# Self-attention's row scores spread over four units, the maxima turned one unit later

## The diff under test

The twelve scores jobs lie three to a unit in units 2 to 5, where they lay four to a unit in units 2 to 4. The maxima job, which needs all of them, is in unit 6 in place of unit 5, and stands last there, as it did in unit 5. The number of jobs and the work of each are as they were.

```diff
--- before.py
+++ after.py
@@ -569,11 +569,11 @@
         jobs.append((("turn", "output")[u - 2], range(TT)))
     if u in (3, 5, 7):
         jobs.append(("sums", (u - 3) // 2))
-    if not last and 2 <= u <= 4:
-        jobs += [("scores", a) for a in range(4 * (u - 2), 4 * (u - 1))]
+    if not last and 2 <= u <= 5:
+        jobs += [("scores", a) for a in range(3 * (u - 2), 3 * (u - 1))]
     if u >= 5:
         jobs += [("context values", c) for c in ([0], [1, 2], [3])[u - 5]]
-    if not last and u == 5:
+    if not last and u == 6:
         jobs.append(("maxima", 0))
     return jobs
```

## The computation

```python
x = x + attn(layernorm(x))            # 8 sequences, causal, 16 heads
x = x + xattn(layernorm(x), ctx, log(weights))
x = x + moe(layernorm(x))

# attn, the stage that the change acts in
scores = jnp.einsum('bhqd,bhkd->bhqk', q, k) / jnp.sqrt(D_K)
scores = jnp.where(causal, scores, -jnp.inf)
attn = jax.nn.softmax(scores, axis=-1)
out = jnp.einsum('bhqk,bhkd->bhqd', attn, v)
```

## Where the time went without the edit

| | |
|---|---|
| time, median of 3 runs | 1018.71 us (1018.1 to 1021.01) |
| profiled execution | 1018.33 us |
| its span | 1016.5 us |
| TensorE busy | 918.7 us, 90% |
| VectorE busy | 806.7 us, 79% |
| ScalarE busy | 595.1 us, 59% |
| GpSimd busy | 160.3 us, 16% |

### Profiler output for the unedited kernel

How to read it: one execution, slowest core, us unless ns; L and a number is a source line. 1 busy time by engine, 2 the same in 40 slices (tenths; PEclk the granted TensorE clock), 3 DMA queues, 4 the chain that set the end, 5 groups by cost and what they waited for, 6 DMA issues and landing times. The chain is left out here.

```text
span 1016.5 us, 25464 instructions
## 1 busy us (share of the span) xinstructions
PE 918.7 (90%) x8720; PEld 451.8 (44%) x8720; DVE 806.7 (79%) x1738; ACT 595.1 (59%) x697; POOL 160.3 (16%) x231
## 2 busy tenths in 40 slices
PE   2749989999469999999999999999999997999998
PEld 1325555555212333333333333333333324888887
DVE  7955666665769999999999999999999933755555
ACT  2414444445404777887878878888788796422221
POOL 8555222233200000000000000000000003200000
PEclk9978999999758999999999999999999997999999
DMA  5370766668843323242424242414142200000000
GB/s 162 124 202 20 223 231 228 229 231 261 223 151 126 77 44 68 54 76 44 74 43 78 40 76 42 78 39 78 39 78 39 41 2 2 1 11 1 10 10 10
DMA packets 55049, 90.68 MB, mean 89 GB/s; under 512 B 8288, under 2 KB 39264, under 8 KB 54616
## 3 DMA queue, kind: packets, MB, share of 16 engines
q1 hardware_dynamic: 55000, 90.04, 34.0%
HBM read 50.46 MB, written 37.98 MB: 87 GB/s over the span
## 5 line engine op out<-in xcount | busy, mean ns | idle before, releaser
L1273 ACT ACTIVATE x_probs<-S 128x1024 f32<-128x1024 f32 (+1 forms) x416 | 423.6, 1026 | 137.4 <-PE S L1200 126.9
L1312 DVE TENSOR_REDUCE x_pmax<-ring 128x1 f32<-128x512 f32 x768 | 474.0, 681 | 21.7 <-PE ring L1149 18.5
L1176 PE MATMUL U<-x_probs,x_v 128*9 128x256 f32 (+1 forms) x3328 | 258.4, 383 | 0.8 <-ACT x_u L1264 0.4
L1149 PE MATMUL ring<-x_k,x_q 51*128 51x512 bf16 x768 | 211.0, 394 | 21.4 <-DMA x_v<-scr_v 11.7
L1200 PE MATMUL S<-x_q,x_k 54*128 54x256 bf16 (+1 forms) x1664 | 165.4, 277 | 0.6 <-ACT x_probs L1273 0.4
L1200 PEld LDWEIGHTS S<-x_q,x_k 54*128 54x128 bf16 (+1 forms) x1664 | 49.2, 96 | 161.3 <-issue 115.9
L1149 PEld LDWEIGHTS ring<-x_k,x_q 51*128 51x128 bf16 x768 | 64.4, 94 | 95.5 <-DVE x_pmax L1312 62.1
L795 ACT ACTIVATE s_probs<-S 128x1024 f32<-128x1024 f32 x64 | 51.6, 811 | 81.1 <-PE S L735 80.0
L1526 ACT ACTIVATE e_silu<-S 128x512 f32<-128x512 f32 x64 | 38.3, 598 | 100.6 <-PE S L1461 100.6
L1176 PEld LDWEIGHTS U<-x_probs,x_v 128*9 128x9 f32 (+1 forms) x3328 | 49.9, 89 | 98.4 <-issue 77.8
L1287 POOL TENSOR_TENSOR x_mparts<-x_nmax,x_zero 128x8 bf16<-128x8 f32 x32 | 6.4, 200 | 510.6 <-DVE x_nmax L1320 510.6
(11 more groups left out here) (175 smaller groups left out, 929.7 us busy)
## 6 DMA issues: line engine op xcount, KB each, us to landing
scr_ks<-c_k SPq DMA_DIRECT2D x48, 400.2 KB, 6.4
x_k<-scr_ks SPq DMA_DIRECT2D x64, 300.2 KB
scr_v<-c_v SPq DMA_DIRECT2D x8, 936.0 KB, 7.5
x_v<-scr_v SPq DMA_DIRECT2D x32, 234.0 KB
c_ctx<-in_ctxT SPq DMA_DIRECT2D x8, 800.5 KB, 6.2
e_wd<-scr_ks_self SPq DMA_DIRECT2D x8, 384.0 KB, 4.1
x_q<-scr_qs SPq DMA_DIRECT2D x64, 48.0 KB
scr_qs_self<-x_k SPq DMA_DIRECT2D x10, 256.0 KB, 3.8
```

The costliest lines, as they stand in the source:

```text
L1149: pe.matmul(ring[r][:], qb[g][rows, j, qt * P:(qt + 1) * P], kb[g][rows, j, RW * c:RW * (c + 1)], start=True, stop=True)\
L1176: mm = pe.matmul(U[32 * t:32 * t + VW, 0:T], vv[g][0:m, kt, t, :], probs[0:m, (g * KT + kt) % 4, par, j * T:(j + 1) * T], start=(kt == 0), ...
L1273: act.activation(probs[0:m, u % 4, :, :], S[0:m, u % 2, :, :], ACT.Exp)\
L1312: dve.tensor_reduce(pmax[:, par, TT * j + qt, c:c + 1], ring[r][:], AX.X, ALU.max).then_inc(drained, 1)
```

## Expected

TensorE was taken as the engine everything follows, idle only where something is late. Seven gaps of 2.7 us, with 0.5 us a batch gained already counted, add about 19 us to 1018.7, giving about 1038 us, range 1031 to 1047.

## On the chip

New time over old: 1.0098, so slower.

| | before | after |
|---|---|---|
| time, median | 1018.4 us (1017.86 to 1021.01, 4 runs) | 1029.83 us (1027.76 to 1031.03, 4 runs) |
| ratio | | 1.0098 (1.0074 to 1.0121) |
| profiled execution, its span | 1018.33 us, 1016.5 us | 1028.65 us, 1026.9 us |
| unit 0 of batch 0 to unit 0 of batch 7 | 163.1 us | 172.8 us |
| mean from unit 0 to unit 0, batches 1 to 7 | 23.7 us | 25.2 us |

The stage around the change holds 9.7 us of the profile's 10.4 us.

The account below looks back on a forecast made before the run.

Parts of the forecast that it names:

- That a gap opens at unit 0 of seven batches: At unit 0 of each batch prepared by another, TensorE idles 2.7 us for the late maxima, about 19 us in all.
- The transfers' time, 4.2 us from issue to first use: Between the maxima's copy and the next batch's unit 0, two transfers need 4.2 us; only about 0.5 us was spare.
- The half microsecond gained on the ring: TensorE's waits for row maxima to free a ring buffer, about 1.0 us a batch, were to shrink by 0.5 us.
- the split's 0.3 us: TensorE's wait for GpSimd's split before the maxima are turned, 0.3 us in batch 3; forecast to be hidden in unit 6.
- the 22.2 us of the sum: End of the maxima's copy in unit 6, forecast at 166.6 with 0.5 us gained, putting unit 0 at 170.8, not 168.10.
- The case for a faster kernel: At unit 0, transfers land within about 1 us, no gap; 0.9 us of waits saved seven times gives 1013 us; chance 0.05.
- That the clock may fall: After the new 3 us gaps at unit 0 the granted clock might drop too, and the time could pass 1045 us.
- the step that this wait isn't shortened: TensorE's 1.1 us wait for the next batch's operands stays, since they are requested only after unit 0's work.
- The other way out, transfers that land within 1 us: Once the long stores have drained, the maxima's transfers land within about 1 us of issue and unit 0's gap vanishes; 1013 us.
- The forecast of 19 us: Total loss at unit 0: 2.7 us of idle TensorE in each of the seven batches that prepare another.

## Looking back

### Why the direction was right and the size was wrong

**The main cause of the slowdown.** The row maxima of the next batch were turned last in unit 6, so VectorE copied them behind the two context-value jobs, about 2.4 us later in the batch than before where the clock held. The two transfers that carry them into the query operand took 3.0 us, while TensorE had 1.1 us of work left, and it waited 1.9 us at unit 0 of each of seven batches, 13.5 us in all. With the maxima put first in unit 6, and nothing else changed, the seven gaps were gone and the kernel's ratio to the one before fell from 1.0098 to 0.9961, by 14 us. With the move to unit 6 alone, without the spreading, the ratio was 1.0145.

**That a gap opens at unit 0 of seven batches: right.** The prediction followed the turned maxima through the copy, the two transfers and unit 0 of the next batch and found little time to spare, and this is the wait that the profile after names.

**The transfers' time, 4.2 us from issue to first use: wrong, and most of the miss.** It was read at batch 0, where the operands of batches 0 and 1 were still being loaded and the DMA engines' share was 0.82. At the later unit 0s the stores of the batch have long ended, the share is 0.04, and the transfers took 3.0 us. With an 820 KB transfer put ahead of them in the same queue at each of these places they took 4.5 to 4.8 us; whether it is the queue or the busy engines that delays them is open. Batch 0 was also a single reading of a time that scatters: in the profile of the changed kernel the same transfers of batch 0 took 3.45 us. This term alone made each gap 1.2 us too long, 8.4 us over seven. The Trainium skill says in "DMA: Bandwidth & Descriptors", section "Latency and other measured facts", that DRAM's latency rises under high load and that it dominates a transfer's fixed part. These two transfers run from SBUF to SBUF, so no run here shows that latency by itself; what they show is 3.0 us at a share of 0.04 and 4.5 us or more at 0.56 and above behind the added transfer.

**The half microsecond gained on the ring: too small.** Without the waits for operands and maxima, and without the split's 0.3 us, a batch took 22.3 us on TensorE before (23.73 - 1.1 - 0.3) and 21.7 us after, in the two whose clock held throughout (24.42 - 1.93 - 0.83 and 25.03 - 1.95 - 1.41). So the ring gave about 0.65 us and the hidden split 0.3 us, 0.95 us together where the copy's time was shortened by 0.5 alone. In the first of the two the copy ended 21.4 us after unit 0 and not the 22.2 us of the sum; the rest of these 0.8 us is mostly a wait for operands of 0.8 and not 1.1 us. That batch cost 0.7 us more than one of before and not 2.7: 1.2 us from the transfers and 0.8 us from the earlier copy are the difference. (The case for a faster kernel priced ring and split at 0.9 us a batch, but its 1013 us is what 0.5 + 0.3 = 0.8 us give.)

**That the clock may fall: right as a risk, but it costs less than feared.** It fell toward 1.2 GHz after five of the seven gaps, although each was only 1.9 us long and stood in a stretch that is otherwise dense. The batches with such a fall took 25.0 to 26.5 us, the two with none 24.4 and 25.0 us. With the gaps filled by spare matmuls the clock held from batch 2 on, and there a batch took 0.7 us less in the mean, which with the ratios of the times (1.0098 and 1.0058) makes 3 to 4 us in all. The prediction had it as an extra of 7 us and more on top of 1038 us. Part of the slowness was hidden, since TensorE would have waited about 1 us for the next operands in unit 2 anyway. So the step that this wait isn't shortened held only where the clock did: in those two batches it was 0.8 and 1.4 us, about as before, and in the slowed ones it was gone.

**The other way out, transfers that land within 1 us: it didn't come.** Even on idle engines they took 3.0 us.

**Where the sum stands.** Seven gaps of 1.9 us give 13.5 us, the clock's falls 3 to 4 us, and against them stand about 0.95 us in each of seven batches, 6.7 us, from the ring and the split. That makes 10 to 11 us, against the 9.7 us measured between the unit 0s of batches 0 and 7. The forecast of 19 us left the clock out, and without it the measured terms give 13.5 - 6.7 = 6.8 us. So it came as near as it did partly by luck: the clock's falls made up for some of what the transfers and the copy were priced too high.

### What to carry to other kernels

When a step that feeds a transfer is moved, trace its whole way to the first use, through the queue of each engine that handles it: here the place within a unit decided between 1.0098 and 0.9961. Take the duration of a transfer from a place where the DMA engines are as busy as they will be at the place in question; the same two small transfers were 3.0 us or 4.5 us by what ran ahead of them or beside them, and one place gave 3.45 us in one profile and 4.2 us in another, so read more than one. And a short gap can cost more than its length where the clock falls after it, and less where the slow stretch ends in a wait that was there anyway.

### What the runs showed of the hardware

TensorE's granted clock fell to the lower level after gaps as short as 1.9 us, but not after each: of seven equal ones five were followed by a fall, for example to a mean of 0.50 over the 4.2 us from 121.8 us. The kernel before had waits of 0.9 to 1.2 us in each of six batches in the same stage, and its clock held at 1.00 there. In between, equal waits went either way: with the maxima moved to unit 6 and the scores left where they were, a wait of 1.5 us for the next operands in batch 1 was followed by a fall (a mean of 0.65 from 108 to 111 us), and with the maxima first in unit 6 one of 1.5 us in batch 3 was not.

```profile
121.80:126.00 4.20, 4.20 (x16) 1.82 (x17) 0.52 (x1) 1.29 (x2) 0.00 (x0) 0.50 0.09 26
```
